# A selective scan whose last part takes u = dt*x*B from TensorE through PSUM

### What does this kernel compute?

```python
x = x + cross_attention(layernorm(x), ctx_768)         # 64 queries, 1601 keys, 16 heads
x = x + state_space(layernorm(x))                      # the stage that changes
x = x + linear_fp6(x)                                  # blocks of 32, then one projection

def state_space(x):                                    # L = 64 tokens, D = 256, N = 64 states
    xn = rmsnorm(x)
    delta, B, C = split(xn @ x_proj_w.T)
    dt = softplus(delta @ dt_proj_w.T + dt_proj_b)
    for each token:                                    # h is [D, N]
        h = exp(dt * A) * h + dt * B * x               # u = dt * x * B
        y = sum over states of h * C
    return (y + x * D) @ out_proj_w.T
```

### What was edited?

For the last part the dt*x of both halves is written three times side by side, transposed by TensorE, and split into a high and a low piece. B of that part is projected the other way round (token rows, three times), split likewise, and spread by a mask to one row for each token. A matmul of the two gives a chunk's u in a PSUM bank; a second adds decay*state of the first part at the first token. The scan reads u from PSUM, its rows have 32 elements instead of 33, and B of that part is no longer stored and loaded. Two of the eight chunks were summed over the states by VectorE, now one is; the first part's sums are split over two steps and use another bank.

```diff
-              "reduce": [17, 17, 17, 17, 17, 17, 17, 17],
+              "reduce": [17, 18, 17, 18, 17, 18, 17, 18],
...
-        at = {"project": [0], "rsqrt": [0], "rs": [1], "dt_bias": [2], "softplus": [2], "dt": [3], "rows": [3],
-              "dta": [4, 4, 5, 6, 7, 8, 0, 0], "dtx": [4],
-              "u": [4, 4, 5, 7, 7, 8, 9, 9],
-              "decay": [4, 5, 6, 7, 8, 9, 0, 0],
+        at = {"project": [0], "rsqrt": [0], "b_high": [1], "rs": [1], "dt_bias": [2], "softplus": [2],
+              "b_low": [2], "b_diag": [2, 4, 6, 8], "dt": [3], "dtx": [3], "dtx_cols": [3], "rows": [2], "seed_decay": [3],
+              "dta": [4, 4, 5, 6, 7, 8, 0, 0], "dtx_low": [4], "mean": [4], "seed": [4], "decay": [4, 5, 6, 7, 8, 9, 0, 0],
+              "u": [4, 5, 6, 7, 8, 9, 10, 11],
               "scan": [5, 6, 7, 8, 9, 10, 11, 12],
-              "gate": [6, 7, 10, 11, 12, 13, 12, 13],
-              "reduce": [7, 8, 11, 12, 13, 14, 13, 14],
+              "gate": [6, 7, 10, 11, 12, 13, 11, 12],
+              "reduce": [7, 8, 10, 11, 12, 13, 13, 14],
...
-REDUCE_ON_DVE = [[i for i in order if p == LAST and i in (6, 7)] for p, order in enumerate(REDUCE_ORDER)]
+REDUCE_ON_DVE = [[i for i in order if p == LAST and i == 7] for p, order in enumerate(REDUCE_ORDER)]
...
 def u_on_dve(p, i):
-    return i < 6 if p == LAST else i < 2
+    return p < LAST and i < 2
...
-    red_ps = [[bank[h + 2 * (p < LAST)][:, 0:256] for h in range(2)] for p in range(NP)]
+    red_ps = [[bank[h][:, 0:256] if p == LAST else bank[6][:, 256 * h:256 * h + 256] for h in range(2)] for p in range(NP)]
+    u_ps = [bank[(2, 7, 3)[i % 3]] for i in range(NCH[LAST])]
...
+    def b_spread(eng, g):                              # g == 0 on VectorE, 1 to 3 on GpSimd
+        s = slice(g * NS[LAST], (g + 1) * NS[LAST])
+        return eng.tensor_tensor(b_diag[:, s], b_split[:, s].bitcast(F32).unsqueeze(2).broadcast_to([K3, NS[LAST], NLAST]),
+                                 same_token[:].unsqueeze(1).broadcast_to([K3, NS[LAST], NLAST]), ALU.mult)
...
 GpSimd
+                if name == "seed_decay":
+                    pool.tensor_tensor(seed[:], dt_[p][:, :, 0:1].broadcast_to([P, 2, STATE]), negA[:], ALU.mult).then_inc(s_seed0, 1)
+                if name == "seed":
+                    pool.tensor_tensor(seed[:], seed[:], hs[p - 1][:, :, :, PARTS[p - 1][1]], ALU.mult).then_inc(s_seed, 1)
...
 ScalarE
+                if name == "b_high":
+                    act.activation(b_split[:], bT_ps, ACT.Copy).then_inc(s_bH, 1)
+                if name == "dtx_low":
+                    act.wait_ge(s_dxT, 1)
+                    act.activation(dtx_cols[:], dtxT_ps, ACT.Copy).then_inc(s_dxH, 1)
...
 VectorE
-                    dve.tensor_tensor(dtx[p][:], xw[p][:], dt_[p][:], ALU.mult).then_inc(s_dtx[p], 1)
+                    dve.tensor_tensor(dtx[p][:], xw[p][:].unsqueeze(2).broadcast_to([P, 2, 3, n]),
+                                      dt_[p][:].unsqueeze(2).broadcast_to([P, 2, 3, n]), ALU.mult).then_inc(s_dtx[p], 1)
+                if name == "dtx_low":
+                    low = slice(NLAST, 2 * NLAST)
+                    dve.wait_ge(s_dxH, 1)
+                    dve.tensor_tensor(dtx_cols[low], dtxT_ps[low], dtx_cols[low].bitcast(F32), ALU.subtract).then_inc(s_dxL, 1)
...
+                    if p == LAST:
+                        dve.wait_ge(s_u, i + 1)
+                        u = u_ps[i][:]
...
-                    dve.tensor_tensor_scan(out=flat, data0=dA[p][:, h, s, :].rearrange("p s q -> p (s q)"), data1=flat,
+                    dve.tensor_tensor_scan(out=flat, data0=dA[p][:, h, s, :].rearrange("p s q -> p (s q)"), data1=u,
                                            initial=0.0, op0=ALU.mult, op1=ALU.add).then_inc(s_scan, 1)
...
 TensorE
+                    if p == LAST:                      # in "project", ahead of the dt projection
+                        pe.wait_ge(s_rc3, 1)
+                        for k in range(2):
+                            last = pe.matmul(bT_ps, rc3[:, k].rearrange("p r q -> p (r q)"), xpT[:, k, 0:STATE],
+                                             start=k == 0, stop=k == 1)
+                if name == "dtx_cols":
+                    pe.wait_ge(s_dtx[p], 1)
+                    for h in range(2):
+                        last = pe.transpose(dtxT_ps[:, P * h:P * h + P], dtx[p][:, h].rearrange("p r q -> p (r q)"), ident[:])
+                if name == "u" and p == LAST:
+                    pe.wait_ge(s_dxL, 1)
+                    pe.wait_ge(*b_spread_done(g))
+                    wait(pe, s_scan, CH0[p] + i - 2 if i >= 3 else 0)
+                    pe.matmul(u_ps[i][:], dtx_cols[:, P * h:P * h + P], b_diag[:, s], start=True, stop=False)
+                    pe.wait_ge(s_seed, 1)
+                    pe.matmul(u_ps[i][:].rearrange("p (s q) -> p s q", q=n)[:, :, 0], ident[:], seed[:, h, s],
+                              start=False, stop=True).then_inc(s_u, 1)
```

More of the change, by code:

```diff
@@ L59 @@
 BC_LOADS = 2
+NLAST = PARTS[LAST][1]
+K3 = 3 * NLAST
 QGROUPS = HEADS // 4
@@ L206, in build_program @@
     mean_mat, fold = sb("mean_mat", [P, P]), sb("fold", [P, P])
+    same_token = sb("same_token", [K3, NLAST])
     exp_bits = sb("exp_bits", [P, 1], I32)
@@ L250, in build_program @@
     xw = [sb("xw" + i, [P, 2, n]) for i, n in per_part]
-    dtx = [sb("dtx" + i, [P, 2, n]) for i, n in per_part]
+    dtx = [sb("dtx" + i, [P, 2, n]) for i, n in per_part[:LAST]]
+    dtx.append(prob[:, 1024:1024 + 2 * K3].rearrange("p (h r q) -> p h r q", h=2, r=3))
     wsq = [sb("wsq" + i, [P, n]) for i, n in per_part]
-    dsum = sb("dsum", [P, 2, PARTS[LAST][1]])
+    dsum = sb("dsum", [P, PARTS[LAST][1]])
     xD = [sb("xD" + i, [P, 2, n]) for i, n in per_part]
@@ L263, in scan_view, with body @@
     def scan_view(bufs, p):
-        n = PARTS[p][1]
-        return bufs[p % 2][:, 0:2 * STATE * (n + 1)].rearrange("p (h s q) -> p h s q", h=2, s=STATE)
+        n = PARTS[p][1] + (p < LAST)
+        return bufs[p % 2][:, 0:2 * STATE * n].rearrange("p (h s q) -> p h s q", h=2, s=STATE)
+    def body(x, p):
+        return x[:, :, 1:] if p < LAST else x
+    after_pv = rows[0:K3, :, :].rearrange("p k d -> p (k d)")
+    b_diag = after_pv[:, 0:STATE * NLAST].rearrange("p (s q) -> p s q", s=STATE)
+    b_split, dtx_cols = after_pv[:, 2048:2048 + STATE], after_pv[:, 2112:2112 + 2 * P]
+    seed = oraw[:, 0:2 * STATE].rearrange("p (h s) -> p h s", h=2)
+    rc3 = oraw[:, 2 * STATE:2 * STATE + 2 * K3].rearrange("p (h r q) -> p h r q", h=2, r=3)
     dA = [scan_view(decay_buf, p) for p in range(NP)]
@@ L300, in build_program @@
     ms_ps = [(bank[7] if p == LAST else misc)[:, 3 * n:4 * n] for p, (_, n) in enumerate(PARTS)]
-    red_ps = [[bank[h + 2 * (p < LAST)][:, 0:256] for h in range(2)] for p in range(NP)]
+    red_ps = [[bank[h][:, 0:256] if p == LAST else bank[6][:, 256 * h:256 * h + 256] for h in range(2)] for p in range(NP)]
     c_ps, out_ps, var_ps, fT_ps = bank[4], bank[5], bank[6], bank[2]
+    mean_ps = bank[0][0:NQ, 2 * P:2 * P + 1]
+    bT_ps, dtxT_ps = bank[3][0:K3, 0:STATE], bank[3][0:K3, STATE:STATE + 2 * P]
+    u_ps = [bank[(2, 7, 3)[i % 3]] for i in range(NCH[LAST])]
     s_x, s_xb, s_vec = sem("x_loaded"), sem("residual_loaded"), sem("vectors_loaded")
@@ L338, in build_program @@
     s_dtaP, s_dtaD, s_dA, s_dAx = sem("dta_ready_pool"), sem("dta_ready_dve"), sem("decay_ready"), sem("state_decay_ready")
+    s_rc3 = sem("residual_repeated")
+    s_bT, s_bH, s_bL = sem("b_transposed"), sem("b_high"), sem("b_low")
+    s_bdD, s_bdP = sem("b_spread_dve"), sem("b_spread_pool")
+    s_dxT, s_dxH, s_dxL = sem("dtx_transposed"), sem("dtx_high"), sem("dtx_low")
+    s_seed0, s_seed1, s_seed, s_u = sem("seed_exponent"), sem("seed_decay"), sem("seed_ready"), sem("u_summed")
     s_uP, s_uD, s_scan = sem("u_ready_pool"), sem("u_ready_dve"), sem("scan_done")
@@ L405, in build_program @@
     act_states = [NS[LAST] * i + k for i in range(NCH[LAST]) if dta_on_act(LAST, i) for k in range(NS[LAST])]
-    ACT_STATES = [act_states[2 * i:2 * i + 2] if i < 5 else act_states[10:] for i in range(6)]
+    ACT_STATES = [act_states[3 * i:3 * i + 3] if i < 5 else act_states[15:] for i in range(6)]
     def decay_done(p, i):
@@ L427, in qprime_bank, with dta, b_spread_done @@
             "p k (r c) -> p k r c", r=count)
+    def dta(eng, p, i):
+        h, g, s = chunk(p, i)
+        t0 = int(p == LAST)
+        n = PARTS[p][1] - t0
+        return eng.tensor_tensor(dA[p][:, h, s, 1:], dt_[p][:, h, t0:].unsqueeze(1).broadcast_to([P, NS[p], n]),
+                                 negA[:, h, s].unsqueeze(2).broadcast_to([P, NS[p], n]), ALU.mult)
+    def b_spread(eng, g):
+        s = slice(g * NS[LAST], (g + 1) * NS[LAST])
+        return eng.tensor_tensor(b_diag[:, s], b_split[:, s].bitcast(F32).unsqueeze(2).broadcast_to([K3, NS[LAST], NLAST]),
+                                 same_token[:].unsqueeze(1).broadcast_to([K3, NS[LAST], NLAST]), ALU.mult)
```

(109 more changed lines are left out.)

### What does the profiler show before the change?

One profiled execution on the slowest core, in us unless ns is written; L12 is line 12 of the kernel. 1 busy time (PEld: TensorE's weight loads), 2 busy tenths in 40 slices (PEclk: granted clock), 3 DMA queues, 4 the chain that ended last, 5 costly groups with the idle time before them and its releaser, 6 DMA issues.

```text
span 177.2 us, 3277 instructions; the slowest of 8 cores (174.4 to 177.2 us)
## 1 busy us (share of the span) xinstructions
PE 142.6 (80%) x917; PEld 126.4 (71%) x917; DVE 116.2 (66%) x225; ACT 74.5 (42%) x206; POOL 73.0 (41%) x82
## 2 busy tenths in 40 slices
PE   5837999899999999999979888686899606873623
PEld 5727989888989999999969786676888505542411
DVE  1175456686384494765443899935497999999541
ACT  2142178757566545453455938015106783000010
POOL 4055064804003000001389999923374992590000
PEclk9965699999999999999999999788559975678555
DMA  3999999000000000000177000000059000000000
GB/s 86 227 293 323 292 311 222 19 0 4 0 0 4 0 4 4 0 0 6 43 234 201 0 6 2 0 0 4 4 203 264 9 0 0 2 0 0 0 0 15
DMA packets 6990, 12.31 MB, mean 69 GB/s; under 512 B 1117, under 2 KB 4094, under 8 KB 6846
## 3 DMA queue, kind: packets, MB, share of 16 engines
q1 hardware_dynamic: 6974, 12.12, 24.1%
HBM read 12.01 MB, written 0.10 MB: 68 GB/s over the span
## 4 chain that ended last, share of the span: by engine, by line
PE 50%; DVE 17%; issue 16%; ACT 6%; DMA 4%; SPq 3%; POOL 1%; DVEq 1%; ACTq 0%; POOLq 0%
PE bank L1235 10%; DVE state L1022 6%; PE bank L1218 5%; PE bank L1237 5%; DMA decay<-wq 4%; PE bank L1199 3%; PE bank L1284 3%; PE bank L1202 3%; PE bank L1208 3%; PE bank L1205 3%; PE bank L1209 3%; PE bank L1267 2%; PE bank L1270 1%; PE bank L1182 1%; ACT decay L768 1%
## 5 line engine op out<-in xcount | busy, mean ns | idle before, releaser
L1235 PE MATMUL bank<-rows,ptH 128*128 128x386 f32 (+1 forms) x104 | 35.3, 391 | 2.7 <-DVE ptL L914 2.0
L1322 PE MATMUL bank<-decay,ident 128*128 128x256 f32 x56 | 20.4, 517 | 9.8 <-DVE decay L1027 7.7
L903 DVE TENSOR_REDUCE cmax<-bank 128x1 f32<-128x384 f32 (+2 forms) x32 | 18.2, 568 | 14.0 <-PE bank L1209 13.8
L1237 PE MATMUL bank<-rows,ptL 128*128 128x194 f32 (+1 forms) x104 | 27.0, 259 | 0.0
L1022 DVE TENSOR_TENSOR_SCAN state<-decay,state 128x528 f32<-128x528 f32 x16 | 26.8, 1709 | 0.0
L914 DVE TENSOR_TENSOR ptL<-bank,ptH 128x384 fp32r<-128x384 f32 (+1 forms) x32 | 18.7, 586 | 10.3 <-ACT ptH L712 10.2
L712 ACT ACTIVATE ptH<-bank 128x384 fp32r<-128x384 f32 (+1 forms) x32 | 16.4, 520 | 21.1 <-PE bank L1218 20.9
L1322 PEld LDWEIGHTS bank<-decay,ident 128*128 128x128 f32 x56 | 13.7, 263 | 13.3 <-issue 11.5
L1235 PEld LDWEIGHTS bank<-rows,ptH 128*128 128x128 f32 (+1 forms) x104 | 20.5, 197 | 3.1 <-issue 3.1
L1237 PEld LDWEIGHTS bank<-rows,ptL 128*128 128x128 f32 (+1 forms) x104 | 20.9, 201 | 0.0
L704 ACT ACTIVATE prob<-bank,nmax 128x384 f32<-128x384 f32 (+2 forms) x32 | 17.3, 592 | 2.1 <-DVE nmax L907 2.0
(11 more groups left out here) (217 smaller groups left out, 281.4 us busy)
## 6 DMA issues: line engine op xcount, KB each, us to landing
bcr<-bc_scratch SPq DMA_DIRECT2D x4, 512.0 KB, 7.8
ct<-bc_scratch SPq DMA_DIRECT2D x4, 512.0 KB, 7.0
decay<-wq SPq DMA_DIRECT2D x4, 256.0 KB, 7.7
decay<-wk SPq DMA_DIRECT2D x4, 256.0 KB, 8.1
wo_s<-wo SPq DMA_DIRECT2D x1, 1024.0 KB, 9.7
state<-ctxT SPq DMA_DIRECT2D x4, 192.0 KB, 6.5
bcr<-ctx SPq DMA_DIRECT2D x2, 288.0 KB, 9.2
state<-ctxT SPq DMA_DIRECT2D x2, 256.0 KB, 5.8
```

The source lines that it names most:

```text
L903: ins = dve.tensor_reduce(cmax[:, t % 2, c:c + 1], bank[c][:, 0:n], AX.X, ALU.max)
L1235: pe.matmul(o_of(t)[:, 0:RW], ptH[i % PT_BUFS][0:m, k, :], rows[0:m, k0 + k, :], start=k0 + k == 0, stop=False)
L1237: last = pe.matmul(o_of(t)[:, 0:RH], ptL[i % PT_BUFS][0:m, k, :], rows[0:m, k0 + k, 0:RH], start=False, stop=k0 + k == KT - 1)
L1322: last = pe.matmul(red_ps[p][h], ident[:], dA[p][:, h, s0:s0 + per, 1:], start=i == half[0] and s0 == s.start, stop=i == half[-1] and s0 + ...
```

### What were the times without the change?

| what | us |
|---|---|
| the profiled execution, its own time | 179.06 |
| its span, on the slowest of 8 cores | 177.2 |
| busy: PE / DVE / ACT / POOL | 142.6 / 116.2 / 74.5 / 73.0 |
| dt of the last part written (L994) | 135.16 |
| first scan of the last part starts (L1022) | 141.31 |
| last yT written (L1042) | 164.86 |

### Faster or slower?

Run time went down by 3.2%.

The changed kernel takes 173.61 us (median of four runs, 173.48 to 174.11), against 179.32 us before on the same chip: a ratio of 0.968, 95% interval 0.965 to 0.971. The profiled execution takes 173.5 us and its span is 171.9 us.

A forecast was written before the change was run, and what follows sets the result against it. VectorE was taken to bound dt to yT: first scan near 143.5 us, then 15.5 to 21 us of VectorE work, yT taken at 162, 12.3 us behind it unchanged. Forecast 176.4 us, range 172.8 to 180.2.

The forecast's parts named there:

- VectorE is the engine that never rests.: Last part, dt (about 135.2 us) to last yT (164.86 us): VectorE makes u, scans, gates and sums without pause.
- The first scan starts near 143.5 us.: Last part: transposes wait behind the first part's sums, then a 2.3 us chain; first scan was at 141.3 before.
- 15.5 us without GpSimd beside it, 21 us at the old means; I take 162.: VectorE's scans, gates, sum and closing reductions after the wait; yT at 159 to 164.5 us, 162 taken, about 3 early.
- The 1.70 us: Mean scan time on VectorE before the change, against 1.25 us with GpSimd idle and 1.9 to 2.1 beside it.
- The 12.3 us behind it stay.: From the last yT to the end: the 12.3 us there were claimed to stay unchanged.
- The way to a slower end, TensorE at its half clock.: Last part's TensorE queue: half clock puts yT near 167 us, kernel at 181.5; slower by over 0.5% given 0.22.
- some 26 us in TensorE's queue: Half-clock case: seven chunk sums of 2.05 us and eight u of about 1.4 us in one queue.

### Why was the prediction right, and its gain half the measured one?

The forecast was 176.4 us, 2.9 us faster; measured were 173.6 us, 5.7 us faster. The side was right and the time lies in the range, but one term was mis-sized.

**The main cause.** VectorE was the engine without a pause from dt to yT, and two things left it. Its six u products, 6.5 us, went to TensorE (and GpSimd's two with them). And the eight scans fell from 14.2 to 9.5 us because their second operand now lies in PSUM, so that they and GpSimd no longer slow each other. Smaller parts are one 1.0 us sum and 0.8 us of VectorE's gates, the products with C (3.6 to 2.8). Each of the two large ones is shown alone: the kernel before with u = `dt*x*B` left out took 173.85 us (ratio 0.967), and the kernel before with all products, but the scans' operand in PSUM, took 175.24 us (0.974). Against these, VectorE waits 6.7 us (4.94, 0.79 and 0.99) for the transposes and u. From dt to the last yT (the summed output, which the closing projection reads) this makes 23.94 us instead of 29.70. The changed kernel with its scans back on an SBUF operand took 177.69 us, and 28.80 us from dt to yT: with the wait to pay, the work that left VectorE gives 0.9 of the 5.8 us. It would be 1.9 without the 1.0 us more that VectorE waits there for TensorE, whose clock stayed low for longer; some 3.7 us are the scans and VectorE's gates beside GpSimd.

**"VectorE is the engine that never rests."** Right: leaving out the last part's u products (six on VectorE, two on GpSimd) shortened the way from dt to yT from 29.70 to 23.96 us, and VectorE still had no pause in it.

**"The first scan starts near 143.5 us."** Right; it was 143.89, and for the reason given. The first part's sums ended on TensorE about when the transposes started, at 141.54 us, 4.8 us after dt*x was there. With half of those sums moved behind the third u, the first scan started at 139.97 us. That the start fits within 0.4 us is in part luck, since dt came 1.1 us later on the core profiled: counted from dt the first scan comes after 7.65 us, where the forecast had 8.3.

**"15.5 us without GpSimd beside it, 21 us at the old means; I take 162."** This is the step that failed. The way from the first scan to yT took 16.29 us, not the 18.5 taken. The term that was mis-sized is the eight scans: the sum set a middle between scans alone and scans beside GpSimd, as if the scan with an operand in PSUM were still slowed by it. It is not: all eight took 1.21 us, those beside GpSimd's work too, and GpSimd's gates fell from 1.92 to 1.33 us. That is 4.7 us on the scans where the middle allowed about half. The Trainium skill, "SBUF — State Buffer", section "Who interferes with whom", says that a VectorE instruction with two SBUF inputs contends with a GpSimd instruction that reads SBUF, and one with at most one SBUF input, outside its two-port modes, does not. The traces agree: beside GpSimd's gates three scans in a row took 2.16 us each before, and scans beside them took 1.21 after. That would have put the sum at its low end, 15.5 us; of the 16.29 measured, 0.99 is a wait for u.

Two readings behind that sum were means of unlike scans. The 1.70 us is over ten scans, two of the first part's among them; the last part's eight took 1.82. And the four in a row of 7.49 us are one of 1.25, which started 0.17 us ahead of a GpSimd gate while the gate took 2.04, and three of 2.16. Beside GpSimd a scan with both operands in SBUF cost 2.1 to 2.25 us there, or nothing itself when it came first.

**"The 12.3 us behind it stay."** Off by 0.6: from yT to the end of the span it is now 11.7. TensorE's granted clock stands at 1.00 from 160 to 164 us, where it had been 0.50 from 164 to 174 before, and the output projection's eight records take 0.66 us instead of 1.12.

**The way to a slower end, TensorE at its half clock.** It was a live risk: between 146 and 150 us the granted clock was 0.50, and a chunk's sums took 2.05 us there. After 152 it was 1.00 and sixteen records took 3.70 us. With the scans on SBUF operands the half clock lasted to about 161 us, the same records took 5.59 us, and yT came at 164.67, near where it was before the change. The forecast of some 26 us in TensorE's queue priced a u too high: no row stands behind its 1.4 us, and in that run two u in a row at the half clock started 0.85 us apart.

Not in the sum at all: dt itself comes 1.1 us later in the profile. Only 0.4 us of it is the residue and the spread of B, which stand before it in VectorE's queue. The other 0.7 was there already when VectorE read the mean squares (127.97 us against 127.28), and lies within the 3 us by which the cores of one execution differ. The 0.4 us cost nothing, because the transposes waited for TensorE until 141.54 us anyway.

### What carries over to other kernels?

Where VectorE and GpSimd work side by side on fp32 operands in SBUF, look for a second operand that can come from PSUM: reading a PSUM bank in its place took 4.3 us off this kernel (179.5 to 175.2) with every product still made, and it sped up the GpSimd side as well. Getting the right operand into PSUM has its own price, here the 6.7 us that VectorE waits for it. When an engine is relieved by a chain through another, price the first item's wait from that engine's queue, and expect a queue reordered around it to give back less than the wait, since the moved work can make waits of its own: with half of the first part's sums moved behind the third u, the scans started 3.3 us earlier from dt on, and yT came 0.5 us earlier on the slowest core, where the moved sums ran at TensorE's half clock; the kernel took 0.9 us less. With that much work on TensorE, its granted clock sets who waits: at 1.00 VectorE did not wait for the last sums, at 0.50 it waited 0.81 us. And a mean over scans hides who came first; look at single ones before a contended price goes into a sum.

### What did the runs show of the hardware?

A scan of 512 elements takes 1.21 us, from SBUF or from PSUM, when GpSimd is idle; beside GpSimd the PSUM form took 1.21, and the SBUF form 1.6 to 2.25 us, except where it started ahead of the GpSimd gate: then it took 1.21 to 1.25 and the gate 2.04 to 2.11, where gates beside PSUM scans took 1.18 to 1.28. TensorE's clock did not return in equal times: in the changed kernel it reached 1.00 by 152 us, after work without a break from 147 us, while with the slower scans TensorE was busy through every stretch from 150 to 160 us and was still granted 0.50. With half of the first part's sums moved behind the third u, it rose between 142 and 144 us on three cores and after 145 us on five, in one execution of one kernel. What decides between them is not shown.
